# The column filter of a wavelet stage in two overlapping groups of 128 columns, and statistics spread over 26 steps

### Which function is being tuned?

```python
def _swt2_level3(a):          # _circ(a, f, dil, axis): sum of f[k] * roll(a, -k * dil, axis), 8 taps
    for dil in (1, 2):
        a = _circ(_circ(a, DEC_LO, dil, 1), DEC_LO, dil, 2)
    d = 4
    aL, aH = _circ(a, DEC_LO, d, 1), _circ(a, DEC_HI, d, 1)
    return (_circ(aL, DEC_LO, d, 2), _circ(aL, DEC_HI, d, 2), _circ(aH, DEC_LO, d, 2), _circ(aH, DEC_HI, d, 2))

xn = _gn(x)                                      # group norm, 32 groups, statistics of each image
res = conv3x3(xn, W_id, b_id)                    # all eight images
cA, cH, cV, cD = _swt2_level3(xn[0])             # of image 0 alone
low_att = _attention(cA, ...)                    # a 1x1 convolution times a scale for each channel
high_att = _attention(cH_cV_cD, ...)
out = leaky_relu(conv3x3(concatenate([low_att, high_att]), W_enc, b_enc), 0.01)
return x + out + res
```

### What was edited?

The windows are grouped anew. The first group reads columns 0 to 127, the second columns 111 to 223 and then 0 to 14, so each group fills 128 partitions and the two overlap. `row_filtered` gets 16 more columns behind its last one, where the first 16 are stored a second time. Of the 56 windows, 19 to 27 and 47 to 55 (18 windows) now need both groups, where 28 did. A half tile has three matmuls each of 222, 114 and 108 columns in place of 246, 90 and 168. The loads of row-filtered data, and the instructions that scale, shift and split it, take 128 partitions for 112. The statistics' 196 chunks are spread evenly over steps 0 to 25 (7 or 8 in a step), where before steps 1 to 25 took 8 each until none was left.

```diff
@@ constants
-    fw = fw.reshape(H, 2 * VW)
+    windows = np.zeros((P, 2, 2 * NI, NTILE))
+    fw = fw.reshape(H, 2 * NI, NTILE)
+    for t in range(NTILE):
+        for w in np.nonzero(fw[:, :, t].any(axis=1))[0]:
+            h = t // (NTILE // 2) if t % (NTILE // 2) < ALONE else int(w >= SECOND)
+            windows[(w - SECOND * h) % H, h, :, t] = fw[w, :, t]
...
-    scratch = nc.dram_tensor("row_filtered", (2, HALF, H, P), F32, kind="Internal").ap()
+    scratch = nc.dram_tensor("row_filtered", (H + WRAP, H, P), F32, kind="Internal").ap()
...
+def columns_at(wc):
+    return ((HALF * wc, HALF), (H, WRAP))[:2 - wc]
+def window(scratch, h, r, count):
+    return scratch[SECOND * h:SECOND * h + P, r:r + count, :].rearrange("w r e -> w (r e)")
@@ stores of the first stage
-                sp.dma_start(scratch[wc, :, HR * hh + first:HR * hh + HR, :].rearrange("w r e -> w (r e)"),
-                             rows[hh][:, first:HR, :, :].rearrange("w r s c -> w (r s c)")).then_inc(rows_out[hh], 16)
+                for w, n in columns_at(wc):
+                    sp.dma_start(scratch[w:w + n, HR * hh + first:HR * hh + HR, :].rearrange("w r e -> w (r e)"),
+                                 rows[hh][0:n, first:HR, :, :].rearrange("w r s c -> w (r s c)")).then_inc(rows_out[hh], 16)
@@ encoder, sync
+        def chunks_by(step):
+            return min(NCK * step // (NE - 2), NCK)
...
-                for wc in range(2):
-                    sp.dma_start(s_in[u % 2][:, wc, 0:rows_of(u), :].rearrange("w r e -> w (r e)"),
-                                 scratch[wc, :, CH * u + 1:CH * u + 1 + rows_of(u), :].rearrange("w r e -> w (r e)"))\
-                      .then_inc(step_in[u % 2], 16)
+                for h in range(2):
+                    sp.dma_start(s_in[u % 2][:, h, 0:rows_of(u), :].rearrange("w r e -> w (r e)"),
+                                 window(scratch, h, CH * u + 1, rows_of(u))).then_inc(step_in[u % 2], 16)
...
-                    if step:
-                        load_stats(CPS * (step - 1) + 4 + i)
+                    if chunks_by(step) + i < chunks_by(step + 1):
+                        load_stats(chunks_by(step) + i + 4)
@@ encoder, gen
                     def both(v):
-                        return tiles(v)[:, :, 2:NTILE].rearrange("p i (h t) -> p i h t", h=2)[:, :, :, 13:27]
+                        return tiles(v).rearrange("p i (h t) -> p i h t", h=2)[:, :, :, ALONE:NTILE // 2]
...
-                        pe.matmul(tiles(o)[:, :, 15:NTILE], lhs[:, 1, a, :], tiles(v)[:, :, 15:NTILE], start=(k == 0), stop=False)
+                        pe.matmul(tiles(o)[:, :, ALONE:NTILE], lhs[:, 1, a, :], tiles(v)[:, :, ALONE:NTILE], start=(k == 0), stop=False)
...
-                        pe.matmul(tiles(o)[:, :, 0:15], lhs[:, 0, a, :], tiles(v)[:, :, 0:15], start=False, stop=False)
+                        pe.matmul(tiles(o)[:, :, 0:ALONE], lhs[:, 0, a, :], tiles(v)[:, :, 0:ALONE], start=False, stop=False)
@@ encoder, vector
-                now = 16 * (step - 1)
+                now, end = 2 * chunks_by(step), 2 * chunks_by(step + 1)
                 for k in range(fresh(step)):
                     lo(tile_of(step, k), m, 2 + k)
-                    if step:
+                    if now < end:
                         stat(now)
                         now += 1
...
-                while step and now < 16 * step - 3:
+                while now < end - 3:
...
-                while step and now < 16 * step:
+                while now < end:
```

More of the change, by code:

```diff
@@ L63 @@
 ROWS = HR * P
+SECOND = HALF - 1
+WRAP = 16
+ALONE = 19
 DEC_LO = [-0.07576571478927333, -0.02963552764599851, 0.49761866763201545, 0.8037387518059161,
@@ L123, in constants @@
                 fw[:, 1, :, t] += high[4 * t - 1 + j][:, None] * bt[:, j]
-    fw = fw.reshape(H, 2 * VW)
-    fw_hi = fw.astype(np.float16)
-    fw_lo = (fw - fw_hi.astype(np.float64)).astype(np.float16)
+    windows = np.zeros((P, 2, 2 * NI, NTILE))
[4 more added lines that the diff above has]
+            windows[(w - SECOND * h) % H, h, :, t] = fw[w, :, t]
+    windows = windows.reshape(P, 2, 2 * VW)
+    fw_hi = windows.astype(np.float16)
+    fw_lo = (windows - fw_hi.astype(np.float64)).astype(np.float16)
     total = moved.sum(axis=0)
@@ L151, in constants @@
         "fh": fh.reshape(2, HALF, NS1).transpose(1, 0, 2).astype(f),
-        "fw": np.stack([fw_hi, fw_lo], 1).reshape(2, HALF, 2, 2 * VW).transpose(1, 0, 2, 3),
+        "fw": np.stack([fw_hi, fw_lo], 2),
         "gw": moved.reshape(2, HALF, NG).transpose(1, 0, 2).astype(f),
@@ L215, in carve @@
                 return (v if dt is F32 else v.bitcast(dt)).rearrange(pattern, **sizes)
-            s_in = [carve(HALF, 2 * CH * P, F32, "w (h r e) -> w h r e", h=2, r=CH) for k in range(2)]
+            s_in = [carve(P, 2 * CH * P, F32, "w (h r e) -> w h r e", h=2, r=CH) for k in range(2)]
             scale_row = carve(P, C, F32, "p c -> p c")
             bias_row = carve(P, 2 * C, F32, "p (s c) -> p s c", s=2)
-            halo_hl = carve(HALF, 2 * P, F16, "w (h k e) -> w h k e", h=2, k=2)
+            halo_hl = carve(P, 2 * P, F16, "w (h k e) -> w h k e", h=2, k=2)
             assert at[0] <= 2 * GS
-            fw = carve(HALF, 2 * 2 * VW, F16, "w (h b n) -> w h b n", h=2, b=2)
+            fw = carve(P, 2 * 2 * VW, F16, "w (h b n) -> w h b n", h=2, b=2)
             assert at[0] <= 3 * GS
-            s_hl = [carve(HALF, 2 * CH * P, F16, "w (h r k e) -> w h r k e", h=2, r=CH, k=2) for k in range(2)]
+            s_hl = [carve(P, 2 * CH * P, F16, "w (h r k e) -> w h r k e", h=2, r=CH, k=2) for k in range(2)]
             in_second = at[0] - 2 * CH * P
-            halo = pool_of[0:HALF, in_second:in_second + 2 * P].rearrange("w (h r e) -> w h r e", h=2, r=1)
+            halo = pool_of[0:P, in_second:in_second + 2 * P].rearrange("w (h r e) -> w h r e", h=2, r=1)
             assert in_second + 2 * P <= 3 * GS <= at[0]
@@ L307, in scaled_rows @@
         vs = v.rearrange("w h r (s c) -> w (h r s) c", s=2)
-        return engine.tensor_tensor(vs, vs, scale_row[0:HALF, :].unsqueeze(1).broadcast_to(tuple(vs.shape)), ALU.mult)
+        return engine.tensor_tensor(vs, vs, scale_row[0:P, :].unsqueeze(1).broadcast_to(tuple(vs.shape)), ALU.mult)
     vs = v.rearrange("w h r (s c) -> w h (r s) c", s=2)
-    return engine.tensor_tensor(vs, vs, scale_row[0:HALF, :].unsqueeze(1).unsqueeze(1).broadcast_to(tuple(vs.shape)), ALU.mult)
+    return engine.tensor_tensor(vs, vs, scale_row[0:P, :].unsqueeze(1).unsqueeze(1).broadcast_to(tuple(vs.shape)), ALU.mult)
 def shifted_rows(engine, v, bias_row):
-    bias = bias_row[0:HALF, :, :].rearrange("w s c -> w (s c)").unsqueeze(1)
+    bias = bias_row[0:P, :, :].rearrange("w s c -> w (s c)").unsqueeze(1)
     if v.shape[2] in (1, CH):
@@ L455, in write @@
                     first = FIRST
-                    sp.dma_start(scratch[wc, :, 0:FIRST, :].rearrange("w r e -> w (r e)"),
+                    sp.dma_start(scratch[HALF:H, 0:FIRST, :].rearrange("w r e -> w (r e)"),
                                  rows[hh][:, 0:FIRST, :, :].rearrange("w r s c -> w (r s c)")).then_inc(rows_first, 16)
-                sp.dma_start(scratch[wc, :, HR * hh + first:HR * hh + HR, :].rearrange("w r e -> w (r e)"),
-                             rows[hh][:, first:HR, :, :].rearrange("w r s c -> w (r s c)")).then_inc(rows_out[hh], 16)
+                for w, n in columns_at(wc):
+                    sp.dma_start(scratch[w:w + n, HR * hh + first:HR * hh + HR, :].rearrange("w r e -> w (r e)"),
+                                 rows[hh][0:n, first:HR, :, :].rearrange("w r s c -> w (r s c)")).then_inc(rows_out[hh], 16)
             sp.dma_start(fh[:, :, :], t["fh"]).then_inc(fh_in, 16)
@@ L481, in sync @@
             sp.wait_ge(measured, 2 * NGR)
-            sp.wait_ge(rows_out[0], 16)
+            sp.wait_ge(rows_out[0], 32)
             sp.wait_ge(rows_first, 16)
-            for wc in range(2):
-                sp.dma_start(halo[:, wc, :, :], scratch[wc, :, 0:1, :]).then_inc(first_in, 16)
+            for h in range(2):
+                sp.dma_start(halo[:, h, :, :].rearrange("w r e -> w (r e)"), window(scratch, h, 0, 1)).then_inc(first_in, 16)
                 for u in range(2):
-                    sp.dma_start(s_in[u][:, wc, :, :].rearrange("w r e -> w (r e)"),
-                                 scratch[wc, :, CH * u + 1:CH * u + CH + 1, :].rearrange("w r e -> w (r e)")).then_inc(first_in, 16)
+                    sp.dma_start(s_in[u][:, h, :, :].rearrange("w r e -> w (r e)"), window(scratch, h, CH * u + 1, CH)).then_inc(first_in, 16)
             sp.dma_start(fw, t["fw"]).then_inc(fw_in, 16)
-            sp.wait_ge(rows_out[0], 32)
+            sp.wait_ge(rows_out[0], 48)
             for k in range(4):
@@ L505, in sync @@
                 sp.wait_ge(first_split, 2 + u)
[L506 to L509, removed]
+                for h in range(2):
```

(22 more changed lines are left out.)

### What did one profiled run look like?

The page is one execution under the profiler, slowest core; times in us unless marked ns, Lnnn a source line. Parts: engine busy times, 40 slices in busy tenths (PEclk is TensorE's granted clock), DMA queues, the critical chain, the costliest instruction groups (busy, mean ns, idle before and its releaser), DMA issues.

```text
span 1790.7 us, 69361 instructions
## 1 busy us (share of the span) xinstructions
PE 1753.9 (98%) x31540; PEld 1506.5 (84%) x31540; DVE 1377.6 (77%) x1807; ACT 1288.0 (72%) x1395; POOL 665.7 (37%) x449
## 2 busy tenths in 40 slices
PE   9999999999999999989999999999999999999997
PEld 9997999999999999975879888667877868996676
DVE  5665577777877877768788788888788887887875
ACT  5554666666666666667878787787878878787884
POOL 0005788888888888744003003011030030030000
PEclk9999999999999999999999999999999999999999
DMA  9884399888888888547999999999999999999994
GB/s 188 244 291 142 108 256 247 207 208 217 211 216 217 214 214 216 140 110 179 249 228 239 235 252 236 234 249 230 242 231 255 239 227 241 241 245 225 251 238 138
DMA packets 132966, 391.86 MB, mean 219 GB/s; under 512 B 49884, under 2 KB 50656, under 8 KB 118464
## 3 DMA queue, kind: packets, MB, share of 16 engines
q1 hardware_dynamic: 132672, 387.43, 83.7%
HBM read 258.88 MB, written 128.45 MB: 216 GB/s over the span
## 4 chain that ended last, share of the span: by engine, by line
PE 52%; ACT 1%; issue 1%; DVE 1%; POOL 0%; DVEq 0%
PE ps L1791 52%; ACT pool_of L1614 0%; DVE pool_of L1621 0%; DVE ps L2001 0%; POOL big L1396 0%; DVE tail L1980 0%; ACT big L1166 0%; ACT pool_of L1908 0%; ACT big L1892 0%; ACT big L1900 0%; ACT big L1179 0%; ACT pool_of L1608 0%; ACT ps L1635 0%; ACT ps L1929 0%; DVE tail L1994 0%
## 5 line engine op out<-in xcount | busy, mean ns | idle before, releaser
L1791 PE MATMUL ps<-big,tail 64*64 64x448 f16 x3840 | 331.1, 349 | 4.1 <-DVE ps L2001 1.2
L1791 PE MATMUL ps<-pool_of 64*64 64x448 f16 x5184 | 310.6, 352 | 10.5 <-DVE pool_of L1627 4.2
L1791 PE MATMUL ps<-big,pool_of 64*64 64x448 f16 x3552 | 306.2, 350 | 4.5 <-issue 3.7
L1791 PE MATMUL ps<-pool_of,tail 64*64 64x448 f16 x4896 | 304.0, 349 | 2.6 <-issue 2.6
L1292 DVE BATCH_NORM_STATS2 pool_of<-big 128x6 f32<-128x448 f32 x392 | 232.3, 616 | 78.5 <-DMA big<-in_x 78.4
L1791 PEld LDWEIGHTS ps<-pool_of 64*64 64x64 f16 x5184 | 219.9, 107 | 61.6 <-issue 10.7
L1791 PEld LDWEIGHTS ps<-pool_of,tail 64*64 64x64 f16 x4896 | 202.7, 106 | 53.6 <-issue 3.3
L1066 PE MATMUL ps<-pool_of 112*128 112x246 f16 x1344 | 218.8, 271 | 3.4 <-DVE pool_of L1280 1.4
L1070 PE MATMUL ps<-pool_of 112*128 112x168 f16 x1344 | 217.8, 243 | 0.0
L1791 PEld LDWEIGHTS ps<-big,tail 64*64 64x64 f16 x3840 | 182.4, 106 | 41.7 <-issue 3.9
L1791 PEld LDWEIGHTS ps<-big,pool_of 64*64 64x64 f16 x3552 | 174.5, 106 | 43.6 <-issue 6.6
(11 more groups left out here) (254 smaller groups left out, 3940.0 us busy)
## 6 DMA issues: line engine op xcount, KB each, us to landing
out<-tail SPq DMA_DIRECT2D x448, 224.0 KB, 3.6
big<-in_x SPq DMA_DIRECT2D x392, 224.0 KB, 5.2
pool_of<-in_x SPq DMA_DIRECT2D x139, 560.0 KB, 7.5
tail<-in_x SPq DMA_DIRECT2D x69, 560.0 KB, 7.7
pool_of<-row_filtered SPq DMA_DIRECT2D x110, 224.0 KB, 4.0
row_filtered<-big SPq DMA_DIRECT2D x2, 6272.0 KB, 22.8
pool_of<-in_x SPq DMA_DIRECT2D x30, 392.0 KB, 7.9
row_filtered<-big SPq DMA_DIRECT2D x4, 1568.0 KB, 9.1
```

The source lines that it names most:

```text
L1791: mm = pe.matmul(psum[bank + r][C * k:C * k + C, 0:NT], wt[i % 2][lanes, h, s, kx, :], v[u][lanes, rows_of(k), kx:kx + W], start=False, st ...
```

### How long did it take before?

| | before |
|---|---|
| time, median of 3 runs | 1794.45 us |
| profiled execution: time, span | 1792.46 us, 1790.7 us |
| PE busy | 1753.9 us (98%) |
| DVE busy | 1377.6 us (77%) |
| ACT busy | 1288.0 us (72%) |
| POOL busy | 665.7 us (37%) |
| DMA | 391.86 MB, 219 GB/s in the mean |
| column filter, each of the lines 1066, 1069, 1070 | 1344 matmuls |
| statistics, line 1292 | 392 instructions, 616 ns each |

### What was predicted before the run?

The prediction took TensorE's column streaming as the bound where the change acts: 35 us saved, less 7 us for poorer fit and statistics meeting stores, gives 28 us gained and 1766 us, range 1756 to 1780.

### Faster or slower?

The edit hardly moved the run time (-0.42%).

| | before | after |
|---|---|---|
| time, median of 8 runs | 1793.05 us | 1786.61 us |
| lowest to highest | 1791.02 to 1796.80 | 1783.43 to 1794.50 |
| profiled execution: time, span | 1792.46, 1790.7 us | 1794.50, 1792.7 us |
| PE busy in the profiled execution | 1753.9 us | 1733.7 us |

The ratio is 0.9958, with a 95% interval of 0.9945 to 0.9972: a gain of 0.42%, 7.5 us of the 1793. Forecast were 1766 us and a range that ended at 1780. The profiled execution of the changed kernel is the longest of its eight, so the two profiles differ by +2.0 us where the medians differ by -6.4. The stages are therefore compared one by one.

What follows compares the result with a forecast made beforehand.

Steps and rivals of the forecast that it cites:

- The gain from the columns: TensorE in the half tiles: 180 fewer streamed columns save 75 to 83 ns each, 34 to 37 us over 448.
- loading weights would not limit 108 columns: TensorE in the half tiles: a matmul starts 0.04 us after one of 90 columns, so only streaming shrinks.
- The statistics in the first steps: First steps: statistics meet the stores of the last rows; part of a joint 7 us loss with poorer fit.
- a term that was too small: 7 us off the gain, for poorer fit in shorter tiles and statistics meeting last-row stores in the first steps.
- a help for the DMA engines: Steps with statistics: the even spread takes 8 chunks down to 7.54, which nearly balances the bytes of larger row loads.
- The doubt whether a remainder and a statistic still fit in a shorter tile: VectorE in shorter tiles: remainder and statistic fit less well; part of the joint 7 us loss.
- The forecast of 28: Whole kernel: predicted gain of 28 us, as 35 from fewer TensorE columns less 7 for fit and statistics.
- The named way to the other side: Statistics wait half as long again beyond 78.4 us, holding remainders and TensorE: 39 us cost, about 1,799 us; slower 0.04.

### Why was the prediction wrong?

- **The gain from the columns was real, and sized too high.** The forecast took 180 fewer columns in a half tile for 75 to 83 ns, and so for 34 to 37 us in all. The half tile went from 0.692 to 0.624 us, 68 ns, which is 30.5 us over 448 half tiles. The 222-column matmuls gave what was expected: three took 0.29 us in place of 0.33. The missing part lies in the other six. The forecast concluded from a 90-column matmul that was followed after 0.04 us that loading weights would not limit 108 columns. But a 90-column matmul used to alternate with one of 168, whose 0.08 us left room for the next load; a pair took 0.122 us for 258 columns (0.042 and 0.080). Now 114 and 108 alternate at 0.055 us each, 0.111 us for 222 columns: 36 columns fewer gave 11 ns, at the forecast's rate they would give 15 to 17. That loads of 128-column weights hold the pairs is an inference from the traces; no run changed only the loads. The Trainium skill, "TensorE: Matmul & The Clock Gate", section "Back-to-back issue gap", has the spacing in a stream of weight loads and matmuls set by both, which is the kind of limit inferred here. Its sustained 81 ns for matmuls of 128 columns is not what these traces show: 55 ns for 108 and 114 columns.
- **The main cause of the small result, and the step that failed: a cost put at nothing.** The forecast counted what happens in the map stage alone and gave no price to the second copy of columns 0 to 15. The first store of each row half now has a companion of 896 KB that leaves from 16 partitions. ScalarE and VectorE may overwrite the rows only when both have landed. ScalarE waited 14.1 us for that, and TensorE stood still for about 4 us twice. After each of these its clock fell: the granted clock was 0.62 and then 0.52 for 4 us each after the first, 0.74 and 0.58 for 5 us each after the second. In all the first `conv` came 15.1 us later, 9.8 us of it idle time of TensorE and 5.4 us longer work. With these stores added to the kernel before it took 12.0 us more (1808.16 us). With them taken out of the changed kernel, and the second group on columns 96 to 223, as much work, it took 9.2 us less (1777.45 us).
- **It is the way the bytes leave, more than the bytes.** With the same bytes stored from 112 partitions the kernel before took only 3.2 us more. The first `conv` was then 3.4 us late and the clock stayed at 1.00, so the price of 16 partitions is paid in the longer wait and in the clock after it, which was lowered twice there. Packets of 56 KB took 2.4 us each in the middle of the big store and 6.3 us in its tail beside the second store, so their size alone is not the reason. What in the 16 partitions limits them stays open.
- **The statistics in the first steps: right mechanism, a part of a term that was too small.** The forecast named them as meeting the stores of the last rows, and took off 7 us for this and the poorer fit of a shorter tile together. It counted the even spread itself as a help for the DMA engines. The first four steps of the map stage together rose from 90.0 to 96.3 us, though 1.05 us less in each, as later ones show, would be 86. With the statistics as before and no second stores the kernel took 1772.09 us, 5.4 us less than with the even spread and no second stores; with none before the step of index 3 the four steps took 84.2 us. Even the statistics as before keep part of the gain back there: 88.4 us.
- **Later steps fit as hoped.** The doubt whether a remainder and a statistic still fit in a shorter tile was unfounded at 7.5 to 8 chunks: most steps took 20.6 us in place of 21.67. It was justified at 8.5 chunks, where their mean was 21.5 us and the kernel took 1782.39 us.
- **The sum.** Of 30.5 us at TensorE, the regrouped filter alone brought 24 (ratio 0.9865), as it kept 3 us of delay in the first four steps and had single later ones of 21 to 22.6 us. With the even spread beside it 18 were left (0.9901), and with the second stores too the 7.5 measured (0.9958). So by these ratios, each to the kernel before as measured beside it, the even spread took back about 6 us and the second stores about 10; each is uncertain by some 4 us, and by medians they are 5.4 and 9.2. With the second stores in place, putting the statistics back as before gave only 2.0 us, within the uncertainty. The forecast of 28 stands close to the filter alone by luck: the 7 us taken off for something else came near the 6 that this kernel loses. The named way to the other side, longer waits of the statistics over the whole stage, did not come: they were 74.0 us in place of 78.4, and nearly all that reached TensorE lay in the first four steps.

### What carries over to other kernels?

When a change needs data in a second place, price that copy where it is made, by the partitions that it leaves from, by what waits until it has landed and by the clock after that wait, before counting what it saves elsewhere. A short matmul that alternates with a long one can cost less than its share, and evening the two out can then save less than the columns say, so compare the spacing of pairs. Spreading background loads evenly over steps is right only where the steps have equal room in the DMA engines; the first steps here still had four stores of 1.6 MB to carry.

### What did the runs show of the hardware?

- A store of 0.92 MB from 16 partitions behind one of 6.4 MB landed 29.3 to 31.0 us after its issue. The same bytes from 112 partitions took 24.6 to 26.8 us, and the big stores themselves 20.7 to 28.6.
- Matmuls of 114 and 108 columns with a load of 128 columns of weights before each started every 55 ns; in a pair with one of 168 columns the next matmul started 42 ns after a 90-column one, of the pair's 122.
- Packets of 56 KB of a store from 112 partitions took 2.4 us each with all 16 DMA engines busy. Of the same size, in the tail where a store from 16 partitions was under way as well, they took 6.3 us.
- After about 4 us without a matmul TensorE's granted clock was 0.62 and 0.52 over the next two stretches of 4 us, and 1.00 again from 100 to 104 us. After a second such wait it was 0.74 and 0.58 over two stretches of 5 us. Where TensorE was busy for 0.71 and 1.31 us of two stretches of 2 us in that time, it stayed at 1.00.
- The second to fourth periods, with 1.6 MB stores beside the statistics, ran at 252 to 269 GB/s in both kernels, against 213 to 216 in the fifth.
